# Feed-forward stage of a two-layer graph network: per-head exponentials on ScalarE, and x and gate chunks in turn

### Which function is being tuned?

```python
fx = (x @ W_fx.T + b_fx).reshape(B, N, H, P).transpose(0, 2, 1, 3)
xm = (x @ W_x.T + b_x).reshape(B, N, H, P).transpose(0, 2, 1, 3)
sw = jax.nn.softmax((xm @ W_slice.T + b_slice) / temp, axis=-1)      # 64 slices per head
snorm = sw.sum(2)
st = jnp.einsum('bhnc,bhng->bhgc', fx, sw) / (snorm + 1e-05)[..., None]
st = st.transpose(0, 2, 1, 3).reshape(B, G, D_INNER)
ot = _hydra(st, ...)     # in_w; conv of 3 taps, silu; forward and backward scan; gate silu(z); norm; out_w
out = jnp.einsum('bhgc,bhng->bhnc', ot, sw).transpose(0, 2, 1, 3).reshape(B, N, D_INNER)
return out @ out_w.T + out_b
```

### What was edited?

- The maxima stay on their partition, in float32. ScalarE takes eight exponentials of 64 columns each, with the head's negated maximum as bias and the sum of the head accumulated in the same instruction. TensorE's transpose of the maxima and its selector matmul, ScalarE's copy of the turned maxima and VectorE's sums go away, with the selector constant's load. VectorE takes the reciprocal of the sums one step earlier.
- The chunks are issued in the order 8, 4, 5, 0, 6, 1, 7, 2, 3 (4 to 8 convolved, 0 to 3 gates) instead of 8, 4 to 7, 0 to 3, and their PSUM banks follow. The skip factor's matmuls and copy use bank 1 instead of bank 0.
- VectorE's drains between dependent instructions become waits on its own semaphores, with other work between them (two taps, the sum of Gm and Gt ahead of the product, the statistics of a tile one turn later).
- The segment matmuls and the transposes ahead of a scan are split, and the points of all engines are placed anew. Gt has one buffer more.

```diff
-        BANK = {8: 1, 4: 2, 5: 3, 6: 1, 7: 2, 0: 3, 1: 1, 2: 2, 3: 3}
+        BANK = {8: 1, 4: 2, 5: 3, 0: 1, 6: 2, 1: 3, 7: 1, 2: 2, 3: 3}
+        ORDER = (8, 4, 5, 0, 6, 1, 7, 2, 3)
...
-                    if p == 2 and j < GB:
-                        pe.wait_ge(s_nm, b + 1)
-                        wait(pe, s_mT, b)
-                        pe.transpose(psm, nm[:, :], IDB[:, :]).then_inc(s_mt, 1)
...
-                        if j < GB:
-                            pe.wait_ge(s_mT, b + 1)
-                            pe.matmul(PS[:, 5, :], mT[:, :], SELH[:, :], start=False, stop=True,
-                                      skip_group_check=True).then_inc(s_lm, 1)
...
                     chunk(5, s_u)
                     pe.wait_ge(s_c1, g * 5 + 1)
-                    chunk(6, s_u)
+                    chunk(0, s_z)
 
                     pe.wait_ge(s_v, g + 1)
                     pe.wait_ge(s_cx, g * 5 + 1)
...
                     point()
 
                     pe.wait_ge(s_c1, g * 5 + 2)
+                    chunk(6, s_u)
+                    pe.wait_ge(s_c1, g * 5 + 3)
+                    chunk(1, s_z)
+                    pe.wait_ge(s_zs, g * 4 + 1)
                     chunk(7, s_u)
-                    pe.wait_ge(s_c1, g * 5 + 3)
-                    chunk(0, s_z)
                     pe.wait_ge(s_c1, g * 5 + 4)
-                    chunk(1, s_z)
-
-                    pe.wait_ge(s_CB, g + 1)
+                    chunk(2, s_z)
+                    pe.wait_ge(s_zs, g * 4 + 2)
+                    chunk(3, s_z)
+
+                    pe.wait_ge(s_c1, g * 5 + 5)
...
-                        last = pe.matmul(PS[q:q + 32, 0, :], fcT[:, q:q + 32], cx[:, k, :], start=True, stop=True,
+                        last = pe.matmul(PS[q:q + 32, 1, :], fcT[:, q:q + 32], cx[:, k, :], start=True, stop=True,
                                          tile_position=(0, q))
...
-                    ahead(0)
+                    segments(0)
                     points(1)
-                    ahead(1)
+                    pe.wait_ge(s_xs, g + 1)
+                    pe.sem_inc(s_null, 1)
+                    for t in range(NT):
+                        last = pe.matmul(PS[:, 1, t * 8:(t + 1) * 8], xdh[:, t * P:(t + 1) * P], S8[:, :],
+                                         start=True, stop=True)
+                    last.then_inc(s_xd, 1)
+                    points(1)
+                    turned(0)
+                    points(1)
+                    segments(1)
+                    turned(1)
                     points(2)
                     scan(0)
                     points(2)
-                    ahead(2)
+                    segments(2)
+                    turned(2)
                     points(2)
                     scan(1)
                     points(2)
-                    ahead(3)
+                    segments(3)
+                    turned(3)
...
-                        if 1 <= j < GB + 1:
-                            dve.wait_ge(s_E, b)
-                            wait(dve, s_sw, b - 1)
-                            dve.tensor_reduce(Z[:, :], E[:, :].rearrange("p (h g) -> p h g", g=G), AX.X, ALU.add)
-                            dve.drain()
-                            dve.reciprocal(rZ[:, :], Z[:, :]).then_inc(s_rz, 1)
...
                         dve.wait_ge(s_lg, b + 1)
-                        wait(dve, s_mt, b)
+                        wait(dve, s_E, b)
                         dve.tensor_reduce(nm[:, :], PS[:, 5, :].rearrange("p (h g) -> p h g", g=G),
                                           AX.X, ALU.max, negate=True).then_inc(s_nm, 1)
...
+                    if p == 3 and j < GB:
+                        dve.wait_ge(s_E, b + 1)
+                        wait(dve, s_sw, b)
+                        dve.reciprocal(rZ[:, :], Z[:, :]).then_inc(s_rz, 1)
...
-                    def taps(i):
+                    def tap(i, back):
                         m = CONV[i]
-                        w = 3 * (m - 4)
-                        dve.wait_ge(s_c0, g * 5 + i + 1)
+                        w = 3 * (m - 4) + 2 - back
+                        if back == 1:
+                            dve.wait_ge(s_c0, g * 5 + i + 1)
+                        else:
+                            dve.wait_ge(s_t1, g * 5 + i + 1)
                         u = PS[:, BANK[m], :].rearrange("p (b l) -> p b l", l=G)
                         dst = (cx[:, m - 4, :] if m < 8 else Dec[:, :]).rearrange("p (b l) -> p b l", l=G)
-                        dve.scalar_tensor_tensor(dst[:, :, 1:], u[:, :, 0:G - 1], cw[:, w + 1:w + 2],
-                                                 dst[:, :, 1:], ALU.mult, ALU.add)
-                        dve.drain()
-                        dve.scalar_tensor_tensor(dst[:, :, 2:], u[:, :, 0:G - 2], cw[:, w:w + 1],
-                                                 dst[:, :, 2:], ALU.mult, ALU.add)
-                        dve.drain().then_inc(s_c1, 1)
+                        dve.scalar_tensor_tensor(dst[:, :, back:], u[:, :, 0:G - back], cw[:, w:w + 1],
+                                                 dst[:, :, back:], ALU.mult, ALU.add).then_inc(s_t1 if back == 1 else s_c1, 1)
...
+                    tap(1, 1)
                     dve.wait_ge(s_sp, g + 1)
                     dve.scalar_tensor_tensor(v, v, 0.0, l, ALU.max, ALU.add)
                     dve.drain()
                     dve.tensor_tensor(dtA[:, :].rearrange("p (t h) -> p t h", h=16), v3,
-                                      nA[:, :].unsqueeze(1).broadcast_to([P, NT, 16]), ALU.mult)
-                    dve.drain().then_inc(s_dv, 1)
-                    taps(1)
+                                      nA[:, :].unsqueeze(1).broadcast_to([P, NT, 16]), ALU.mult).then_inc(s_dv, 1)
+                    tap(1, 2)
                     silu(0)
                     point()
-                    taps(2)
+                    tap(2, 1)
                     silu(1)
-                    point()
-                    taps(3)
+                    tap(2, 2)
+                    point()
                     silu(2)
+                    gate(0)
...
+                    def whole(t):
+                        n = g * NT + t
+                        dve.wait_ge(s_G, n + 1)
+                        dve.tensor_tensor(Gm[:, t % GS, :], Gm[:, t % GS, :], Gt[:, 1 + t % 2, :], ALU.add)\
+                           .then_inc(s_Gs, 1)
 
                     def weigh(t):
                         n = g * NT + t
-                        dve.wait_ge(s_G, n + 1)
+                        dve.wait_ge(s_Dec, n + 1)
+                        dve.wait_ge(s_Gs, n + 1)
                         wait(dve, s_Y, n - 1)
-                        dve.tensor_tensor(Gm[:, t % GS, :], Gm[:, t % GS, :], Gt[:, 1, :], ALU.add)
-                        dve.wait_ge(s_Dec, n + 1)
-                        dve.drain()
                         dve.tensor_tensor(W[:, t % 2, :], Dec[:, :], Gm[:, t % GS, :], ALU.mult).then_inc(s_W, 1)
...
+                        if j >= 2:
+                            b = g * GB + j - 2
+                            dve.wait_ge(s_X, b + 1)
+                            dve.bn_stats(C["ST"][:, ds(b * 6, 6)], C["xs"](b))
                         if j >= 1:
                             b = g * GB + j - 1
                             dve.wait_ge(s_o, b + 1)
                             dve.tensor_tensor(C["xs"](b), PS[:, 2 + (j - 1) % 2, 0:P], C["xs"](b), ALU.add).then_inc(s_X, 1)
-                            dve.drain()
-                            dve.bn_stats(C["ST"][:, ds(b * 6, 6)], C["xs"](b))
+                    b = g * GB + GB - 1
+                    dve.wait_ge(s_X, b + 1)
...
                 def skip(n, t):
-                    wait(pool, s_W, n)
-                    spread(Gt[:, 1, :], xd[:, t * 8:t * 8 + 8], IDM[:, :])
-                    pool.drain().then_inc(s_G, 1)
+                    wait(pool, s_W, n - 1)
+                    spread(Gt[:, 1 + t % 2, :], xd[:, t * 8:t * 8 + 8], IDM[:, :]).then_inc(s_G, 1)
...
-                            act.wait_ge(s_mt, b + 1)
-                            wait(act, s_lm, b)
-                            act.copy(mT[:, :], psm).then_inc(s_mT, 1)
-                    if p == 3 and j < GB:
-                        act.wait_ge(s_lm, b + 1)
-                        wait(act, s_sw, b)
-                        act.activation(E[:, :], PS[:, 5, :], ACT.Exp).then_inc(s_E, 1)
+                            act.wait_ge(s_nm, b + 1)
+                            wait(act, s_rz, b)
+                            wait(act, s_sw, b)
+                            for h in range(HF):
+                                q = slice(h * G, (h + 1) * G)
+                                last = act.activation(E[:, q], PS[:, 5, q], ACT.Exp, bias=nm[:, h:h + 1],
+                                                      accum_out=Z[:, h:h + 1])
+                            last.then_inc(s_E, 1)
```

More of the change, by code:

```diff
@@ L597, in ffn0 @@
     NG = B // GB
-    NW2 = 16
+    NW2 = 15
```

(155 more changed lines are left out.)

5 lines of the change are left out of this document (3 added, 2 removed).

### What did one profiled run look like?

The page is one execution under the profiler, slowest core; times in us unless marked ns, Lnnn a source line. Parts: engine busy times, 40 slices in busy tenths (PEclk is TensorE's granted clock), DMA queues, the critical chain, the costliest instruction groups (busy, mean ns, idle before and its releaser), DMA issues. The chain is left out here.

```text
span 1891.2 us, 40894 instructions
## 1 busy us (share of the span) xinstructions
PE 1312.6 (69%) x13301; PEld 940.1 (50%) x13382; DVE 1113.3 (59%) x2655; ACT 892.1 (47%) x1893; POOL 931.0 (49%) x1020
## 2 busy tenths in 40 slices
PE   3578836878888788887888879757930002999980
PEld 3466624445464454644545445336830001999970
DVE  6478855665756556565465664456862111777764
ACT  2467725454545544445445454325731112667650
POOL 0278813461724617346173370712706774777770
PEclk9699967999999999999989999877555555999995
DMA  4391020000000000000000000020001112444438
GB/s 120 40 144 21 0 102 1 1 1 1 1 2 1 1 1 1 2 1 1 2 1 2 1 1 2 1 111 1 1 0 41 52 54 68 134 140 137 139 98 267
DMA packets 105968, 80.15 MB, mean 42 GB/s; under 512 B 10908, under 2 KB 100648, under 8 KB 105206
## 3 DMA queue, kind: packets, MB, share of 16 engines
q1 hardware_dynamic: 88694, 57.42, 13.1%
q0 software_dynamic: 8704, 16.93, 2.5%
q10 hardware_dynamic: 8448, 4.20, 0.7%
HBM read 33.66 MB, written 31.74 MB: 35 GB/s over the span
## 5 line engine op out<-in xcount | busy, mean ns | idle before, releaser
L1345 POOL TENSOR_TENSOR t_b_sw<-t_b_E,t_b_rZ 128x512 f32<-128x512 f32 x64 | 69.4, 1085 | 298.9 <-DVE t_b_rZ L1114 293.0
L2167 POOL DMA_INDIRECT moe_outs<-t_f_yo,t_f_XR x144 | 173.3, 1204 | 79.0 <-issue 57.3
L2014 POOL DMA_INDIRECT moe_rows<-t_d_XR,t_d_pos x128 | 123.0, 961 | 75.3 <-issue 40.4
L2076 PE MATMUL PS<-t_IDB,t_f_XR 128*128 128x128 bf16 x288 | 28.2, 221 | 184.7 <-DMA t_f_XR<-moe_rows 184.0
L1351 POOL TENSOR_TENSOR t_b_swb<-t_b_sw,t_b_swb 128x512 bf16<-128x512 f32 x64 | 76.6, 1197 | 106.0 <-ACT t_b_swb L1446 102.6
L2091 PE MATMUL PS<-t_f_xT,t_d_wall 128*128 128x256 bf16 x432 | 118.8, 275 | 2.2 <-issue 2.0
L2092 PE MATMUL PS<-t_f_xT,t_d_wall 128*128 128x256 bf16 x432 | 118.3, 274 | 0.0
L2093 PE MATMUL PS<-t_f_xT,t_d_wall 128*128 128x256 bf16 x432 | 118.3, 274 | 0.0
L894 PE MATMUL PS<-t_b_stl,t_b_winh 128*128 128x512 bf16 x288 | 112.6, 391 | 2.1 <-issue 1.1
L2076 PEld LDWEIGHTS PS<-t_IDB,t_f_XR 128*128 128x128 bf16 x288 | 19.4, 99 | 185.9 <-DMA t_f_XR<-moe_rows 185.9
L895 PE MATMUL PS<-t_b_sth,t_b_winl 128*128 128x512 bf16 x281 | 109.5, 390 | 0.0
(11 more groups left out here) (388 smaller groups left out, 4652.4 us busy)
## 6 DMA issues: line engine op xcount, KB each, us to landing
t_f_wt<-t_d_wall SPq DMA_DIRECT2D x72, 192.0 KB
moe_rows<-t_a_fill SPq DMA_DIRECT2D x1, 9360.0 KB, 75.7
t_f_XR<-moe_rows SPq DMA_DIRECT2D x72, 130.0 KB
t_g_y<-moe_outs SPq DMA_DIRECT2D x32, 256.0 KB, 5.9
t_X<-in_x SPq DMA_DIRECT2D x8, 512.0 KB, 7.4
out_x<-t_X ACTq DMA_DIRECT2D x16, 256.0 KB, 6.0
t_d_w<-in_dw SPq DMA_DIRECT2D x1, 3072.0 KB, 14.6
t_b_WinT<-in_bWin SPq DMA_DIRECT2D x1, 2336.0 KB, 8.5
```

What stands on the lines that cost most here:

```text
L2014: pool.indirect_dma_start(XS, bass.IndirectOffsetOnAxis(pos[:, k, b:b + 1], 0), XR[:, r, k, j, :], None).then_inc(s_sc[r], 16)
L2167: pool.indirect_dma_start(YS, bass.IndirectOffsetOnAxis(XR[:, r, j, P:P + 1].bitcast(I32), 0), yo[:, r, j, :], None, bounds_check=2 * C["B ...
```

### How fast was the old version?

| what | value |
|---|---|
| median of 3 runs | 1882.59 us (1879.06 to 1895.72) |
| profiled execution: its own time | 1893.04 us |
| profiled execution: span | 1891.2 us |
| PE busy | 1312.6 us (69%) |
| DVE busy | 1113.3 us (59%) |
| ACT busy | 892.1 us (47%) |
| POOL busy | 931.0 us (49%) |
| granted TensorE clock, mean | 0.856 |

### What was predicted before the run?

TensorE was taken to set the pace in the feed-forward stage, its waits in the front holding up the back; half of 75 us plus 5 us gave about 42 us less, 1841 us, range 1790 to 1895.

### Faster or slower?

Slower: a run takes 2.9% more time than it did.

The changed kernel takes 1943.31 us (median of 4 runs, 1941.16 to 1946.53), the kernel before 1880.82 us beside it: ratio 1.029, 95% interval [1.023, 1.036]. It is slower by about 62 us; a gain of 42 us was forecast. The profiled execution took 1942.9 us, its span is 1941.1 us. The profiled execution of the kernel before was one of its longer ones (1893.0 us), so the two spans lie 49.9 us apart and not 62.

The account below looks back on a forecast made before the run.

Parts of the forecast that it names:

- Two TensorE steps go: Front: transpose of maxima and selector matmul go, 1.3 us per tile in 56 overlapped tiles, at most 75 us won.
- The eight exponentials with sums: Front, ScalarE: eight make 2.4 us, one exponential and a copy go; ScalarE gains about 1.6 us per tile, 90 us.
- Part of ScalarE's load comes back as waits: ScalarE's copies and tanhs feed TensorE's next chunks, so half of the 75 us gain is given back.
- The strongest way to the other side: Accumulated sums double the exponentials: 4.9 us block before PSUM evacuations, 112 us against 75, about 1920 us; slower given 0.16.
- Alternating the back's chunks and replacing VectorE's drains by waits on its own semaphores: Back: work spreads between PSUM bank reuses and self-waits replace short drains, 5 us less.

### Why was the prediction wrong?

The forecast was 1841 us, 42 us faster; measured were 1943 us, 62 us slower. In this kernel a group's front (the softmax part, tile by tile) is threaded into the back (the state-space block) of the group ahead, for seven of eight groups. The main cause is the place of one copy in ScalarE's program. The change moved the exponentials one step forward in the front, ahead of the copy that takes an earlier tile's turned tokens out of PSUM, and TensorE's token matmuls of the next step wait for that copy, since they write the same bank. TensorE stood 105.0 us for it in 34 waits; before, 0.7 us in four. With that copy alone moved back ahead of the exponentials, the changed kernel takes 1850.6 us, 93 us less. The converse holds too: in the kernel before, the copy put into the step behind, after its single exponential, costs 55 us with no work added (1944.4 us). About half of what the copy's place costs in the seven overlapped backs is standing and about half the lower clock behind it (an estimate from the traces with the copy behind and ahead, worked out in the last section).

Point by point:

- Two TensorE steps go, worth 1.03 us of standing and 0.3 us of work per tile, 75 us at most. The steps and the waits ahead of them, 45.2 us in 44 tiles, did go. But TensorE stands for whatever comes last in a tile's chain, and a later link became longer than the one taken out: four waits of 93.6 us in the seven overlapped backs gave way to two of 107.6 us.
- The eight exponentials with sums make 2.4 us, and ScalarE gains 90 us. This was right: they start 0.29 us apart, a block of 2.3 us, and ScalarE's busy time rose from 892.1 to 992.4 us, 1.57 us for each of 64 tiles against 1.6 forecast (the 90 us count 56).
- Part of ScalarE's load comes back as waits, and half of the 75 us is given back for it. This is the step that failed. It spread the block's cost over ScalarE's work as a share, and over the copies that feed the back's chunks, where it had to be followed in order: which instruction stands behind the block, and who waits for that one. The copy behind it costs 93 us (1943.3 us, and 1850.6 us with the copy ahead), where half of 75 us was allowed for. The diff, read beside ScalarE's program, shows it ahead of a run: the exponentials moved from the fourth step into the branch of the third that comes ahead of the copy.
- The strongest way to the other side was a sum that costs each exponential a second step, 4.9 us a block in front of the PSUM copies: 1920 us. It had the side and the place right and the reason wrong: the sum reads are there (512 of them, 230 ns each), but overlap with the exponentials, so the block is 2.3 us and its place is enough; with the same reads and the copy ahead the kernel is 1.8% faster than before.
- Alternating the back's chunks and replacing VectorE's drains by waits on its own semaphores bring 5 us. With the old softmax put back, this new back measures 1889.9 us, ratio 1.003 [0.999, 1.006]: nothing. With the new softmax it is worth 29 us (copy behind) or 52 us (copy ahead). The effects don't add, and why is open.
- The first group's front, a bare chain without a back beside it, had no term in the sum. It went from 51.4 to 71.8 us, two fifths of the 49.9 us between the spans of the two traces.

With the copy ahead the change gives 1850.6 us, near the 1841 us forecast; but that doesn't make the sum right: the kernel with the old back, the new softmax and the copy ahead, which by the sum should have held nearly all of the gain, is 0.7% slower than the kernel before (1902.8 us). Whether ScalarE's load is what it loses there was not isolated.

### What carries over to other kernels?

Where engines work in written order and meet by semaphores, cost a moved block by what stands behind it: list for the engine that gets it the next instructions and who waits for each, above all copies that free a PSUM bank. Place short copies that another engine waits for ahead of long blocks. An engine that is half idle on average can still hold up the busiest one in every tile.

### What did the runs show of the hardware?

A wait of TensorE cost more than its length, since the matmuls behind it ran at the lower of its two clock levels (1.2 GHz instead of 2.4 GHz). Windows of the changed kernel around one such wait (us; busy time of PE, weight loads, DVE, ACT, POOL; granted clock): TensorE works at the full granted clock, stands 3.6 us, works on at about half of it (0.56), then comes back:

```profile
902.00:905.00 3.00, 2.95 (x54) 2.15 (x52) 1.13 (x4) 2.35 (x5) 0.00 (x0) 1.00 0.00 0
905.00:908.60 3.60, 0.00 (x0) 0.01 (x1) 2.50 (x5) 3.60 (x20) 3.09 (x3) 1.00 0.00 0
908.60:912.50 3.90, 3.88 (x16) 2.52 (x17) 2.46 (x4) 0.93 (x2) 3.56 (x4) 0.56 0.00 0
912.50:915.00 2.50, 2.48 (x22) 1.68 (x20) 0.26 (x1) 1.55 (x4) 0.00 (x0) 1.00 0.01 3
```

The float32 matmuls that follow show what it costs, in the changed kernel and with the copy ahead of the exponentials (seven backs each; same shape and count):

```profile
L960 PE MATMUL PS<-t_b_Rf,t_b_UF 128*128 128x512 f32 x56 | 49.8, 988 | 0.0
```

```profile
L960 PE MATMUL PS<-t_b_Rf,t_b_UF 128*128 128x512 f32 x56 | 37.1, 750 | 0.0
```

"TensorE: Matmul & The Clock Gate" in the Trainium skill (HAM oscillation) describes this swing for waits on transfers; here the waits are on another engine's copy, and the trace agrees that the clock falls behind them. How much of the 93 us is clock and how much standing was not isolated by a run. The traces allow an estimate for the seven overlapped backs, which are 75.9 us shorter with the copy ahead, at a mean granted clock of 0.96 against 0.91: the busy time of the weight loads, equal in number, fell by 5.6%, and at that share about 40 of the 75.9 us is the clock (708.55 us of matmul busy time x 5.6%).

A ScalarE activation with an accumulated sum takes two instructions in the trace, 336 and 230 ns by their durations for 128x64 float32, but such pairs start 0.29 us apart.
